# A transformer decoder layer on eight cores: 41 matmuls on constants taken out of two order tables

## The diff under test

The 20 `busy` and 9 `warm` entries are taken out of LAYER_1, and the 12 `busy` entries out of LAYER_2. All other entries keep their order; the functions behind the entries stay, uncalled. The diff, cut to places that show entries of each kind (the tables' lines are filled anew, so that many more lines differ in form):

```diff
 LAYER_1 = """
...
-conv.0.0.3 pj.0.1.1 conv.0.1.1 conv.0.1.2 tap.0.1 pj.0.2.0 split.3 split.4 split.5 tap.0.2 conv.0.1.3 busy.0.0
-conv.0.2.1 conv.0.2.2 conv.0.2.3 split.6 conv.0.3.1 tap.0.3 silu.0.0 conv.0.3.2 tap.0.4 pj.0.2.1 conv.0.3.3 split.7
+conv.0.0.3 pj.0.1.1 conv.0.1.1 conv.0.1.2 tap.0.1 pj.0.2.0 split.3 split.4 split.5 tap.0.2 conv.0.1.3 conv.0.2.1
...
-busy.0.7 tap.1.1 busy.0.8 tap.1.2 jac.0.2 conv.1.2.1 busy.0.9 split.11 split.12 conv.1.2.2 pj.1.3.0 jac.0.3 pj.1.3.1
-conv.1.2.3 jac.0.4 busy.0.10 conv.1.3.1 jac.0.5 conv.1.3.2 split.13 busy.0.11 jac.0.6 conv.1.3.3 pj.1.4.0 jac.0.7
...
-context_keys.0.3 proj_out.3.0.1 proj_out.3.0.2 ot_gate.3.1 warm.0.0 ot.3.1 acc.3.0 apply.0.0 proj_out.3.0.3
-proj_out.3.1.0 proj_out.3.1.1 proj_out.3.1.2 proj_out.3.1.3 acc.3.1 xturn.0.0 seed.0.0 warm.0.1 warm.0.2 warm.0.3
-warm.0.4 warm.0.5 apply.0.1 warm.0.6 xturn.0.1 warm.0.7 warm.0.8
+context_keys.0.3 proj_out.3.0.1 proj_out.3.0.2 ot_gate.3.1 ot.3.1 acc.3.0 apply.0.0 proj_out.3.0.3 proj_out.3.1.0
+proj_out.3.1.1 proj_out.3.1.2 proj_out.3.1.3 acc.3.1 xturn.0.0 seed.0.0 apply.0.1 xturn.0.1
 """
...
 LAYER_2 = """
 A.0 rope.0.0 sign.0.0 rope.0.1 sign.0.1 rope.0.2 B.0.0 B.0.1 split_q.2 A.1 B.0.2 sign.0.2 C.0 B.1.0 split_k.2
-rope.1.0 D.0 sign.1.0 busy.0.0 rope.1.1 rope.1.2 scale.0 B.1.1 busy.0.1 B.1.2 A.2 busy.0.2 busy.0.3 split_o.0
-sign.1.1 busy.0.4 busy.0.5 busy.0.6 busy.0.7 busy.0.8 busy.0.9 busy.0.10 split_q.3 busy.0.11 rope.2.0 E.0 C.1 B.2.0
+rope.1.0 D.0 sign.1.0 rope.1.1 rope.1.2 scale.0 B.1.1 B.1.2 A.2 split_o.0 sign.1.1 split_q.3 rope.2.0 E.0 C.1 B.2.0
```

More of the change, by code:

```diff
@@ L222 @@
 gate.0.0 pj.0.0.0 pj.0.0.1 pj.0.1.0 gate.0.1 tap.0.0 gate.0.2 conv.0.0.1 gate.0.3 gate.0.4 conv.0.0.2 split.2
-conv.0.0.3 pj.0.1.1 conv.0.1.1 conv.0.1.2 tap.0.1 pj.0.2.0 split.3 split.4 split.5 tap.0.2 conv.0.1.3 busy.0.0
-conv.0.2.1 conv.0.2.2 conv.0.2.3 split.6 conv.0.3.1 tap.0.3 silu.0.0 conv.0.3.2 tap.0.4 pj.0.2.1 conv.0.3.3 split.7
-split.8 pj.0.3.0 tap.0.5 pj.0.3.1 conv.0.4.1 split.9 pj.0.4.0 busy.0.1 conv.0.4.2 tap.0.6 silu.0.1 pj.0.4.1
-conv.0.4.3 conv.0.5.1 pj.0.5.0 silu.0.2 conv.0.5.2 pj.0.5.1 conv.0.5.3 busy.0.2 busy.0.3 conv.0.6.1 conv.0.6.2
@@ L227 @@
-busy.0.4 conv.0.6.3 pj.0.6.0 conv.0.7.1 conv.0.7.2 pj.0.6.1 conv.0.7.3 pj.0.7.0 pre.0 tap.0.7 pj.0.7.1 kv.0 silu_q.0
-busy.0.5 pj.1.0.0 pj.1.0.1 busy.0.6 squares.0 tap.1.0 pj.1.1.0 krs.0 decay.0.0 ssq.0 knorm.0 conv.1.0.1 conv.1.0.2
-conv.1.0.3 decay.0.1 kht.0 pj.1.1.1 kk.0 pj.1.2.0 pj.1.2.1 conv.1.1.1 split.10 jac.0.0 conv.1.1.2 jac.0.1 conv.1.1.3
-busy.0.7 tap.1.1 busy.0.8 tap.1.2 jac.0.2 conv.1.2.1 busy.0.9 split.11 split.12 conv.1.2.2 pj.1.3.0 jac.0.3 pj.1.3.1
-conv.1.2.3 jac.0.4 busy.0.10 conv.1.3.1 jac.0.5 conv.1.3.2 split.13 busy.0.11 jac.0.6 conv.1.3.3 pj.1.4.0 jac.0.7
@@ L232 @@
[L232 to L256, removed]
@@ L257 @@
-pj.3.6.0 lev_y.2.0 context_rows.0 tap.3.6 pj.3.6.1 kdec.2 split.41 lev_t.2.0 proj_out.1.1.1 conv.3.5.2 silu.3.1
-conv.3.5.3 conv.3.6.1 lev_y.2.1 silu.3.2 split.42 conv.3.6.2 pj.3.7.0 lev_t.2.1 acc.1.0 pj.3.7.1 lev_y.2.2
+conv.0.0.3 pj.0.1.1 conv.0.1.1 conv.0.1.2 tap.0.1 pj.0.2.0 split.3 split.4 split.5 tap.0.2 conv.0.1.3 conv.0.2.1
+conv.0.2.2 conv.0.2.3 split.6 conv.0.3.1 tap.0.3 silu.0.0 conv.0.3.2 tap.0.4 pj.0.2.1 conv.0.3.3 split.7 split.8
+pj.0.3.0 tap.0.5 pj.0.3.1 conv.0.4.1 split.9 pj.0.4.0 conv.0.4.2 tap.0.6 silu.0.1 pj.0.4.1 conv.0.4.3 conv.0.5.1
@@ new lines @@
+pj.0.5.0 silu.0.2 conv.0.5.2 pj.0.5.1 conv.0.5.3 conv.0.6.1 conv.0.6.2 conv.0.6.3 pj.0.6.0 conv.0.7.1 conv.0.7.2
+pj.0.6.1 conv.0.7.3 pj.0.7.0 pre.0 tap.0.7 pj.0.7.1 kv.0 silu_q.0 pj.1.0.0 pj.1.0.1 squares.0 tap.1.0 pj.1.1.0 krs.0
+decay.0.0 ssq.0 knorm.0 conv.1.0.1 conv.1.0.2 conv.1.0.3 decay.0.1 kht.0 pj.1.1.1 kk.0 pj.1.2.0 pj.1.2.1 conv.1.1.1
+split.10 jac.0.0 conv.1.1.2 jac.0.1 conv.1.1.3 tap.1.1 tap.1.2 jac.0.2 conv.1.2.1 split.11 split.12 conv.1.2.2
+pj.1.3.0 jac.0.3 pj.1.3.1 conv.1.2.3 jac.0.4 conv.1.3.1 jac.0.5 conv.1.3.2 split.13 jac.0.6 conv.1.3.3 pj.1.4.0
@@ new lines @@
+jac.0.7 at.0 tap.1.3 split.14 pj.1.4.1 jac.0.8 tap.1.4 pj.1.5.0 conv.1.4.1 jac.0.9 tap.1.5 pj.1.5.1 conv.1.4.2
+conv.1.4.3 jac.0.10 conv.1.5.1 jac.0.11 conv.1.5.2 jac.0.12 conv.1.5.3 pj.1.6.0 mask.0.1 jac.0.13 pre.1 expand.0
+pj.1.6.1 split.15 jac.0.14 silu.1.0 silu.1.1 pj.1.7.0 conv.1.6.1 split.16 tap.1.6 turn.0 kdec.0 mask.0.2 split.17
+split.18 pj.1.7.1 plus_one.0 tap.1.7 conv.1.6.2 lev_y.0.0 conv.1.6.3 lev_t.0.0 conv.1.7.1 split.19 conv.1.7.2
+silu.1.2 z.0.0 lev_y.0.1 silu_q.1 conv.1.7.3 lev_t.0.1 split.20 split.21 z.0.1 lev_y.0.2 z.0.2 lev_t.0.2 z.0.3
@@ new lines @@
+solve0.0.0 kv.1 squares.1 solve1.0.0 krs.1 decay.1.0 solve2.0.0 ssq.1 state.0.0 knorm.1 decay.1.1 kht.1 split.22
+state.0.1 kk.1 ksqs.0 split.23 pj.2.0.0 jac.1.0 tap.2.0 pj.2.0.1 at.1 onorm.0.0 solve0.0.1 conv.2.0.1 pj.2.1.0
+split.24 split.25 jac.1.1 conv.2.0.2 solve1.0.1 tap.2.1 jac.1.2 pj.2.1.1 conv.2.0.3 tap.2.2 solve2.0.1 jac.1.3
+conv.2.1.1 pj.2.2.0 pj.2.2.1 mask.1.1 conv.2.1.2 conv.2.1.3 jac.1.4 conv.2.2.1 outs.0 tap.2.3 onorm.0.1 osum.0
+jac.1.5 tap.2.4 ot.0.0 conv.2.2.2 pj.2.3.0 split.26 conv.2.2.3 split.27 jac.1.6 ot_gate.0.0 pj.2.3.1 jac.1.7
@@ new lines @@
+pj.2.4.0 tap.2.5 split.28 conv.2.3.1 jac.1.8 pj.2.4.1 conv.2.3.2 mask.1.2 conv.2.3.3 jac.1.9 proj_out.0.0.0 jac.1.10
+conv.2.4.1 split.29 silu.2.0 pj.2.5.0 jac.1.11 conv.2.4.2 pj.2.5.1 jac.1.12 ot.0.1 conv.2.4.3 conv.2.5.1 jac.1.13
+conv.2.5.2 proj_out.0.0.1 jac.1.14 expand.1 silu.2.1 tap.2.6 tap.2.7 pj.2.6.0 conv.2.5.3 split.30 pj.2.6.1 turn.1
+pj.2.7.0 conv.2.6.1 pj.2.7.1 ot_gate.0.1 lev_y.1.0 silu.2.2 proj_out.0.0.2 conv.2.6.2 lev_t.1.0 proj_out.0.1.0
+kdec.1 lev_y.1.1 conv.2.6.3 split.31 proj_out.0.0.3 lev_t.1.1 conv.2.7.1 proj_out.0.1.1 lev_y.1.2 acc.0.0
@@ new lines @@
+proj_out.0.1.2 lev_t.1.2 proj_out.0.1.3 acc.0.1 solve0.1.0 plus_one.1 conv.2.7.2 kv.2 conv.2.7.3 solve1.1.0 pre.2
+silu_q.2 z.1.0 squares.2 solve2.1.0 z.1.1 krs.2 decay.2.0 knorm.2 ssq.2 decay.2.1 state.1.0 kht.2 split.32 state.1.1
+kk.2 at.2 onorm.1.0 z.1.2 split.33 ksqs.1 z.1.3 jac.2.0 solve0.1.1 split.34 pj.3.0.0 jac.2.1 conv.3.0.1 pj.3.0.1
+tap.3.0 jac.2.2 solve1.1.1 pj.3.1.0 jac.2.3 solve2.1.1 conv.3.0.2 conv.3.0.3 pj.3.1.1 mask.2.1 jac.2.4 split.35
+outs.1 tap.3.1 ot.1.0 split.36 jac.2.5 pj.3.2.0 conv.3.1.1 ot_gate.1.0 jac.2.6 pj.3.2.1 conv.3.1.2 osum.1 conv.3.1.3
@@ new lines @@
+proj_out.1.0.0 tap.3.2 conv.3.2.1 tap.3.3 jac.2.7 proj_out.1.0.1 jac.2.8 pj.3.3.0 conv.3.2.2 onorm.1.1 jac.2.9
+pj.3.3.1 conv.3.2.3 jac.2.10 conv.3.3.1 silu.3.0 pre.3 conv.3.3.2 pj.3.4.0 split.37 split.38 jac.2.11 pj.3.4.1
+ot.1.1 mask.2.2 conv.3.3.3 proj_out.1.0.2 jac.2.12 proj_out.1.0.3 conv.3.4.1 conv.3.4.2 tap.3.4 jac.2.13 split.39
+plus_one.2 ot_gate.1.1 expand.2 pj.3.5.0 conv.3.4.3 split.40 jac.2.14 conv.3.5.1 tap.3.5 pj.3.5.1 proj_out.1.1.0
+turn.2 pj.3.6.0 lev_y.2.0 context_rows.0 tap.3.6 pj.3.6.1 kdec.2 split.41 lev_t.2.0 proj_out.1.1.1 conv.3.5.2
@@ L259 @@
+silu.3.1 conv.3.5.3 conv.3.6.1 lev_y.2.1 silu.3.2 split.42 conv.3.6.2 pj.3.7.0 lev_t.2.1 acc.1.0 pj.3.7.1 lev_y.2.2
 proj_out.1.1.2 conv.3.6.3 lev_t.2.2 proj_out.1.1.3 conv.3.7.1 tap.3.7 acc.1.1 solve0.2.0 kv.3 silu_q.3 conv.3.7.2
```

## What the kernel has to compute

```python
def layernorm(x): return (x - mean(x)) / sqrt(var(x) + 1e-5)

# layer 1: gated delta rule; 8 key heads, 16 value heads, head size 128
q, k, v = split(silu(causal_conv(x @ W_qkv, conv_w)))       # 512 -> 4096, 4 taps
z, beta = x @ W_z, sigmoid(x @ W_b)
g = -exp(A_log) * softplus(x @ W_a + dt_bias)
for t in range(256):                                        # per head
    S = S * exp(g[t]); S = S + outer(k[t], (v[t] - k[t] @ S) * beta[t]); o[t] = q[t] @ S
x = layernorm(x + (rms(o) * norm_weight * silu(z)) @ W_out)

# layer 2: cross attention on ctx (256 x 128), 16 heads
q_big = rope((x @ Wq.T) per head @ w_kc_q)                  # 384 per head
scores = (q_big @ W_qr) @ (rope(ctx) @ W_kr).T
x = layernorm(x + ((softmax(scores) @ rope(ctx)) @ w_kc_kv.T) @ Wo.T)

# layer 3: feed-forward with signs of the weights, 512 -> 2048 -> 512
x = layernorm(x + ffn(x))
```

## The kernel as it stood

| | before |
|---|---|
| median of three runs | 399.88 us (397.99 to 400.44) |
| profiled execution, its own time | 399.11 us |
| its span, first to last instruction, slowest core | 397.3 us (the eight cores: 393.7 to 397.3) |
| mean granted TensorE clock, the eight cores | 0.976 to 0.988 |
| TensorE matmul busy | 369.1 us (93%), 3017 instructions |
| TensorE weight load busy | 294.5 us (74%) |
| GpSimd, VectorE, ScalarE busy | 249.1, 239.3, 233.6 us |

### Its profile

How to read it: one execution, slowest core, us unless ns; L and a number is a source line. 1 busy time by engine, 2 the same in 40 slices (tenths; PEclk the granted TensorE clock), 3 DMA queues, 4 the chain that set the end, 5 groups by cost and what they waited for, 6 DMA issues and landing times. The chain is left out here.

```text
span 397.3 us, 7805 instructions; the slowest of 8 cores (393.7 to 397.3 us)
## 1 busy us (share of the span) xinstructions
PE 369.1 (93%) x3017; PEld 294.5 (74%) x3017; DVE 239.3 (60%) x477; ACT 233.6 (59%) x496; POOL 249.1 (63%) x215
## 2 busy tenths in 40 slices
PE   6799888999999999999999988799999999998993
PEld 3788777899679977896569547678887887656881
DVE  1566895298775778555542355657855668454534
ACT  2669357844758435765335422768767757657750
POOL 0277789768897989769414712787956957231432
PEclk9589999999999999999999999899999999999998
DMA  7999040720033000042009709995999396500001
GB/s 156 323 302 277 25 158 2 200 107 2 0 102 114 2 2 2 0 135 81 0 2 270 233 4 217 332 241 162 148 267 268 86 250 138 157 13 1 2 0 53
DMA packets 11701, 48.04 MB, mean 121 GB/s; under 512 B 1296, under 2 KB 1808, under 8 KB 9872
## 3 DMA queue, kind: packets, MB, share of 16 engines
q1 hardware_dynamic: 11664, 47.54, 42.7%
HBM read 47.01 MB, written 0.52 MB: 120 GB/s over the span
## 5 line engine op out<-in xcount | busy, mean ns | idle before, releaser
L1221 POOL TENSOR_TENSOR w_low<-wp,w_high 128x512 fp32r<-128x512 f32 x31 | 40.1, 1309 | 23.8 <-ACT w_high L892 23.6
L574 PE MATMUL bank<-xh,w_high 128*128 128x256 f32 x192 | 43.5, 323 | 4.3 <-ACT w_high L892 3.4
L1721 POOL TENSOR_TENSOR rot<-rot 128x1024 f32<-128x1024 f32 (+1 forms) x16 | 29.3, 1840 | 28.5 <-DVE rot L1636 28.5
L574 PE MATMUL bank<-xl,w_high 128*128 128x256 f32 x192 | 37.1, 289 | 0.0
L574 PE MATMUL bank<-xh,w_low 128*128 128x256 f32 x192 | 37.0, 289 | 0.0
L574 PEld LDWEIGHTS bank<-xh,w_high 128*128 128x128 f32 x192 | 29.9, 200 | 5.8 <-issue 3.9
L817 PE MATMUL bank<-wo,at 128*128 128x512 f32 x64 | 33.9, 622 | 0.0
L1221 POOL TENSOR_TENSOR w_low<-wz,w_high 128x512 fp32r<-128x512 f32 x16 | 20.4, 1279 | 18.7 <-ACT w_high L892 18.7
L574 PEld LDWEIGHTS bank<-xl,w_high 128*128 128x128 f32 x192 | 29.9, 198 | 0.0
L574 PEld LDWEIGHTS bank<-xh,w_low 128*128 128x128 f32 x192 | 29.8, 198 | 0.0
L1634 DVE TENSOR_TENSOR rot<-bank,cosq 128x512 f32<-128x512 f32 x24 | 16.5, 686 | 17.3 <-PE bank L1459 15.7
(11 more groups left out here) (292 smaller groups left out, 1106.2 us busy)
## 6 DMA issues: line engine op xcount, KB each, us to landing
wp<-in_W_qkv SPq DMA_DIRECT2D x8, 512.0 KB, 12.6
wp<-in_W_qkv SPq DMA_DIRECT2D x4, 1024.0 KB, 13.3
wz<-in_W_z SPq DMA_DIRECT2D x4, 1024.0 KB, 8.6
wo<-in_W_out SPq DMA_DIRECT2D x4, 1024.0 KB, 8.6
wkq<-in_w_kc_q SPq DMA_DIRECT2D x4, 768.0 KB, 11.7
wkv<-in_WgT SPq DMA_DIRECT2D x6, 512.0 KB, 9.8
wp<-in_WqT SPq DMA_DIRECT2D x6, 512.0 KB, 9.6
wkv<-in_WuT SPq DMA_DIRECT2D x5, 512.0 KB, 8.5
```

What stands on the lines that cost most here:

```text
L574: ins = pe.matmul(bank, w[:, k, :], x[:, k, :], start=(k == 0 and part == 0), stop=(k == DC - 1 and part == 2))
L1221: pool.tensor_tensor(wl[n % RING], raw_tile(n), wh[n % RING].bitcast(F32), ALU.subtract).then_inc(g_wl, 1)
L1721: pool.tensor_tensor(rot[:, tiles], rot[:, tiles], rot2[:, tiles], ALU.add).then_inc(g_rope, 1)
```

## A guess before measuring

The prediction took TensorE's order to bound the kernel where the change acts, with its clock set against the matmuls saved: 399.9 - 1 + 1.8 + 0.9 + 2 = 403.6 us. It predicted 403.5 us, range 399 to 409 us.

## On the chip

Change in run time: +0.91%.

| | before | after |
|---|---|---|
| median, the two timed together (6 runs each) | 399.48 us | 403.62 us (400.96 to 404.62) |
| ratio, 95% interval | | 1.0091 (1.0068 to 1.0114) |
| profiled execution, its own time | 399.11 us | 400.96 us |
| its span, the eight cores | 393.7 to 397.3 us | 396.1 to 399.1 us |

A forecast was written before the change was run, and what follows sets the result against it.

The forecast's parts named there:

- About ten of the 41 lie on the path, so about 1 us comes back: Across TensorE's order: most of the 41 matmuls stand in waits, about ten hold up real work; removal gives back 1 us.
- A matmul of 256 columns costs 1/11 us in a queue, and 1/6 us at half clock: TensorE queues: eleven matmuls in 1 us at 2.4 GHz, 6 in 1 us at 1.2 GHz.
- Stage A begins at half clock, its 24 matmuls lose 1.8 us and the next 12 of stage B up to 0.9 us: Entry of layer 2, about 237 us: TensorE nearly idle from 232.7 us, so stage A takes 4.0 instead of 2.2 us.
- The loss at the entry adds to the time before in full: Behind stages A and B TensorE is nearly always busy, so their +1.8 and +0.9 us stay in the time.
- Another drop between 43 and 60 us, 2 us on the slowest core: Short jac steps leave gaps, so the clock drops on some cores: an estimated +2 us for the slowest.
- Sum 403.6 us: Whole kernel: 399.9 - 1 + 1.8 + 0.9 + 2 = 403.6; slower by over 1% 0.45, within 1% 0.50.
- The other side, 395 us, if the clock held: Clock holds or falls harmlessly, all 41 on the path: 5 us back, about 395 us; faster by over 1% 0.05.

The follow-up runs named there:

- the second trace: The changed kernel (all 41 matmuls out) timed and traced again with no edit: 403.58 us, ratio 1.0108 to before; the profiled execution took 403.18 us.

## Afterwards

### Why the prediction was right, and where its terms missed

The main cause of the longer time (median 403.62 instead of 399.48 us, +4.1 us; ratio 1.0091) is TensorE's granted clock. Without the matmuls it fell to 0.50, that is from 2.4 to 1.2 GHz, in two gaps: among the short jac steps of the first group of heads, between 42 and 55 us, and, from about 235 us on, at the entry of layer 2 (the way from the first transposes of layer 1's normed rows over stage A to stage E). In both traces of the changed kernel every core that lost the clock in both gaps ended later than every core that did not. On the slowest core of the second trace (401.4 us, against 397.3 us in the trace of the kernel before) the jac steps took 3.3 us more and the entry 3.4 us more; it had reached the jac steps 2.7 us earlier.

For the slowest core, which is the metric, the entry weighs more: with the 9 matmuls at the end of layer 1 put back alone the kernel took 1.0008 of the time before, with the 20 around the jac steps alone 1.0044, with the 12 of layer 2 alone 1.0085, where the change has 1.0091. What is left in the jac steps alone (0.0008) and at the entry alone (0.0044) adds up to less than the whole (0.0091), as the late cores are those that lose in both. On the mean core the jac steps weigh no less: they took 0.8 and 1.5 us more in the two traces, the entry 0.5 and 1.2 us more. That the clock is the cause and not the matmuls' places in the order was shown by leaving all 41 where they were with 16 columns each instead of 256 or 512: 1.0078, and the clock fell in the jac steps on three and at the entry on six of the eight traced cores.

- *About ten of the 41 lie on the path, so about 1 us comes back.* This step failed: nothing that can be measured came back. Two cores, one of each kernel, which after their first jac step lost the clock only at about 251 us, both took 341.7 us from there to the last gate or up matmul of layer 3. The 34 matmuls that stand in this stretch, 10 of the 12 us, thus cost no time that shows, since they stood in waits for other engines; the seven ahead of it are not in this comparison.
- *A matmul of 256 columns costs 1/11 us in a queue, and 1/6 us at half clock.* This reading was off: the eleven and six matmuls counted in a stretch of 1 us include those that only reach into it. By their starts, one matmul of stage A came every 0.11 us at full clock and every 0.21 us at half of it.
- *Stage A begins at half clock, its 24 matmuls lose 1.8 us and the next 12 of stage B up to 0.9 us.* The place was right: the clock fell there on 15 of 16 traced cores, against 3 of 8 before. The sizes were off in opposite ways. From the first transposes of the normed rows to stage B a core that kept its clock took 10.2 us and the slowest core of the second trace 12.7 us. Both came to stage A 5.7 us after the transposes, so stage A alone lost 2.5 us, and stage B had the full clock again.
- *The loss at the entry adds to the time before in full.* This was taken for granted, and it doesn't hold: before, some cores already lost the clock there or at 251 us (28.1 to 31.2 us from the transposes to stage E). What was added to the slowest core was 1.0 us in one trace of the changed kernel (30.5 against 29.5 us) and 3.4 us in the other, where a second drop at 254 us came on top, which the prediction didn't have.
- *Another drop between 43 and 60 us, 2 us on the slowest core.* It came on 8 of 16 traced cores; the way through the jac steps took 17.2 to 17.3 us instead of 15.2 us on five of them, 16.4 us on one, and 18.5 to 18.6 us on two, among them the slowest core of the second trace (+3.3 us).
- *Sum 403.6 us.* The median is 403.62 us, and within the range of 399 to 409 us. The agreement to a tenth is luck: a gain of 1 us that did not come, an entry whose cost had in part been there before, a drop in the jac steps that was larger than forecast, and a core that had come early to the jac steps cancel out.
- *The other side, 395 us, if the clock held.* The clock didn't hold, and where it did, nothing came back (the first point).

With all 41 matmuls in place but 16 columns wide the clock fell at the entry on six of eight cores; over all traces it fell there on 5 of 24 cores with the 9 of 512 columns and on 37 of 40 without them or with narrow ones. The Trainium skill, "TensorE: Matmul & The Clock Gate", section "What's actually happening", says of the gate: "the default state is throttled, and activity releases the throttle." These counts agree with it. On the slowest core of the second trace stage A started at half clock behind a wait at 238 us, and so did the work at 254 us behind the next wait. The same page of the Trainium skill, section "HAM oscillation — how this bites in real kernels", has it that a wait which is long enough makes the matmuls behind it start at the low rate, again at every such wait. The trace agrees in these two places; on the slowest core of the first trace the clock stayed at 1.00 behind a wait as long as that at 254 us (2.46 against 2.45 us).

One thing stays open: what decides on which core a gap costs the clock. With the 9 alone put back no core of the traced execution lost it at the entry, although with the same 9 three of eight cores did before and two of eight did with the 20 there as well. Over these three kernels none of the nine cores that had been late from the jac steps lost the clock at the entry, and five of the fifteen others did. Whether that delay moves the entry to where the clock holds, or it was chance, was not tried.

### What to carry to other kernels

A matmul whose result nobody reads can be free and worth its place, as the 9 were, or free and of no use, as the 12 were: look whether it stands in a wait of TensorE, and price its removal by the clock of the work behind that wait, not by its own duration. Where a gap is filled, the work done in it counts and not the number of instructions. On several cores, ask which losses fall on the same core: a loss on cores that are not last costs nothing, and two moderate ones on one core set the time.

### What was not expected of the hardware

The cores of one execution, with the same program, lost the clock at different places and for different lengths: in the second trace of the changed kernel one core was at half clock from 42.4 to 52.6 us, one from 43.4 to 46.8 us, and three not at all in the jac steps. In the executions of the changed kernel without a trace the span went with the mean granted clock as well: cores at 0.988 took 395.7 to 395.9 us, cores at 0.952 to 0.953 took 401.9 to 402.9 us.
